# Attention over 16 images: the first half of O read key tile by key tile, the next image's X made before that half's results

## The diff under test

TensorE takes O's first query group with the key tile as the outer loop and the four chunks inside (`o_by_key`), for every image; V's low parts are waited for four at a time at first and then one by one, and the semaphore that frees V's tiles is raised in group 1 alone. DVE does `centre`, `split_x`, the four steps of the k row and the column sums in one go, then results 0 and 1 of group 0, the raw T sums, results 2 and 3, and the T splits.

```diff
--- before.py
+++ after.py
@@ -552,25 +552,24 @@
             def o_by_chunk(b, grp):
 
                 pe.wait_ge(s_ptlo, NT * b + HT * grp + HT)
-                steps = [(g, j) for g in range(KC) for j in range(NT)]
-                steps.remove((0, NT - 1))
-                steps.insert(2 * (NT - 1), (0, NT - 1))
-                for g, j in steps:
-                    if grp == 0 and g == 0:
-                        pe.wait_ge(s_vlo, NT * b + j + 1)
-                    last = o_step(grp, g, j)
-                    if j == NT - 1:
-                        last.then_inc(s_o, 1)
+                for g in range(KC):
+                    for j in range(NT):
+                        last = o_step(grp, g, j)
+                    last.then_inc(s_o, 1)
 
             def o_by_key(b, grp):
 
                 pe.wait_ge(s_ptlo, NT * b + HT * grp + HT)
                 for j in range(NT):
+                    if grp == 0 and j == 0:
+                        pe.wait_ge(s_vlo, NT * b + KC)
+                    elif grp == 0 and j >= KC:
+                        pe.wait_ge(s_vlo, NT * b + j + 1)
                     for g in range(KC):
                         last = o_step(grp, g, j)
                         if j == NT - 1:
                             last.then_inc(s_o, 1)
-                    if j < NT - 1:
+                    if grp == 1 and j < NT - 1:
                         last.then_inc(s_vfree, 1)
 
             def first_u(half, chunk):
@@ -606,7 +605,7 @@
                     first_scores(n)
                 for j in range(NT):
                     v_turn(0, j)
-                o_by_chunk(0, 0)
+                o_by_key(0, 0)
                 o_by_key(0, 1)
                 for n in s_prod:
                     pe.sem_inc(s_prod[n], PAIRS)
@@ -649,7 +648,7 @@
                 p4(b, PAIRS - 1)
                 for j in range(2, NT):
                     v_turn(b, j)
-                o_by_chunk(b, 0)
+                o_by_key(b, 0)
                 if has_next:
                     o_by_key(b, 1)
                 else:
@@ -1173,23 +1172,22 @@
 
             def finish(b, has_next):
 
-                result(b, 0, 0)
                 if has_next:
                     centre(b + 1)
+                    for k in range(KC):
+                        split_x(b + 1, k)
+                    for k in range(KC):
+                        add_kdot(b + 1, k, blocks_out[:])
+                    image_sums(b + 1, blocks_out[:])
+                result(b, 0, 0)
                 result(b, 0, 1)
                 if has_next:
-                    for k in range(KC):
-                        split_x(b + 1, k)
-                result(b, 0, 2)
-                if has_next:
-                    for k in range(KC):
-                        add_kdot(b + 1, k, blocks_out[:])
-                result(b, 0, 3)
-                if has_next:
-                    image_sums(b + 1, blocks_out[:])
                     for name in RIGHT:
                         for kk in range(KH):
                             raw_t(b + 1, kk, name)
+                result(b, 0, 2)
+                result(b, 0, 3)
+                if has_next:
                     for name in ("T1", "T3", "T2"):
                         for kk in range(KH):
                             split_t(b + 1, name, kk)
```

## The program it belongs to

```python
# x: (16, 512, 32, 32) float32, 32 groups
xn = group_norm(x, gn_gamma, gn_beta)
q = conv1x1(xn, wq, bq).reshape(B, C, H * W)
k = conv1x1(xn, wk, bk).reshape(B, C, H * W)
v = conv1x1(xn, wv, bv).reshape(B, C, H * W)
energy = jnp.einsum('bci,bcj->bij', q, k) * C ** -0.5
attn = jax.nn.softmax(energy, axis=-1)
out = jnp.einsum('bij,bcj->bci', attn, v).reshape(B, C, H, W)
return conv1x1(out, wp, bp) + x
```

## Where the time went without the edit

| | us |
|---|---|
| median of the timed runs | 2033.4 |
| the profiled execution, its time | 2033.84 |
| its span | 2032.0 |
| TensorE matmuls busy | 2013.3 (99%) |
| DVE busy | 1603.1 (79%) |
| ScalarE busy | 787.2 (39%) |
| granted TensorE clock, mean | 1.00 |
| one matmul 128x512, start to start, in O | 0.227 |
| first matmul of the first O group in the image shown | 993.30 |
| load of a `res` buffer, issue to landing, median of the run | 3.6 |
| the same in the image shown, least, median, most | 2.5, 3.2, 4.3 |

### Its profile

The page is one execution under the profiler, slowest core; times in us unless marked ns, Lnnn a source line. Parts: engine busy times, 40 slices in busy tenths (PEclk is TensorE's granted clock), DMA queues, the critical chain, the costliest instruction groups (busy, mean ns, idle before and its releaser), DMA issues.

```text
span 2032.0 us, 26835 instructions
## 1 busy us (share of the span) xinstructions
PE 2013.3 (99%) x8750; PEld 1638.7 (81%) x8750; DVE 1603.1 (79%) x2834; ACT 787.2 (39%) x1201; POOL 20.8 (1%) x41
## 2 busy tenths in 40 slices
PE   9999999999999999999999999999999999999999
PEld 5877887888878888888888878888788888888887
DVE  8578787878878788787887878778787887878872
ACT  3234425244343443424334253443434434244340
POOL 0000000000000000000000000000000000000000
PEclk9999999999999999999999999999999999999999
DMA  4453544536344363444635445364453635446243
GB/s 166 156 189 112 177 154 134 175 113 207 114 155 155 134 212 114 149 145 145 201 119 155 151 138 191 108 186 144 136 174 114 213 107 162 148 137 209 88 137 112
DMA packets 182600, 306.57 MB, mean 151 GB/s; under 512 B 16688, under 2 KB 147760, under 8 KB 174384
## 3 DMA queue, kind: packets, MB, share of 16 engines
q1 hardware_dynamic: 181184, 303.12, 45.1%
q10 hardware_dynamic: 1392, 3.15, 0.4%
HBM read 201.34 MB, written 104.86 MB: 151 GB/s over the span
## 4 chain that ended last, share of the span: by engine, by line
PE 82%; DVE 8%; DMA 4%; issue 2%; SPq 2%; ACT 2%; DVEq 0%; POOL 0%; ACTq 0%; POOLq 0%
PE ps L425 27%; PE ps L426 27%; PE ps L427 27%; DMA scratch<-blocks_out 3%; DVE blocks_out L1122 2%; SPq L314 1%; ACT up_hi L696 1%; DMA w_pt<-wp_t 1%; PE ps L673 1%; DVE blocks_in L1002 1%; DVE res L984 1%; DVE blocks_in L1014 1%; DVE blocks_in L1019 1%; DVE blocks_in L1008 0%; ACT res L734 0%
## 5 line engine op out<-in xcount | busy, mean ns | idle before, releaser
L425 PE MATMUL ps<-up_hi,tv_hi 128*128 128x512 f32 x1024 | 398.6, 389 | 2.6 <-DVE tv_lo L1133 2.6
L427 PE MATMUL ps<-up_hi,tv_lo 128*128 128x512 f32 x1024 | 398.4, 389 | 0.0
L426 PE MATMUL ps<-up_lo,tv_hi 128*128 128x512 f32 x1024 | 398.4, 389 | 0.0
L1122 DVE STREAM_TRANSPOSE blocks_out<-prob 128x1024 f32<-128x1024 f32 x128 | 159.4, 1246 | 106.4 <-DMA scratch<-blocks_out 102.8
L756 ACT ACTIVATE up_hi<-blocks_in 128x1024 fp32r<-128x1024 f32 x128 | 135.5, 1059 | 239.1 <-DMA blocks_in<-scratch 239.1
L425 PEld LDWEIGHTS ps<-up_hi,tv_hi 128*128 128x128 f32 x1024 | 192.2, 188 | 43.5 <-DVE tv_lo L1133 3.5
L426 PEld LDWEIGHTS ps<-up_lo,tv_hi 128*128 128x128 f32 x1024 | 192.2, 188 | 39.9
L427 PEld LDWEIGHTS ps<-up_hi,tv_lo 128*128 128x128 f32 x1024 | 192.2, 188 | 39.8
L425 PE MATMUL ps<-ms_hi,x_hi 128*128 128x512 f32 x512 | 200.7, 392 | 0.6
L746 ACT ACTIVATE prob<-ps,neg_shift 128x1024 f32<-128x1024 f32 x128 | 142.7, 1115 | 149.4 <-DVE neg_shift L1106 149.4
L425 PE MATMUL ps<-tv_hi,up_hi 128*128 128x512 f32 x480 | 190.2, 396 | 9.2 <-DVE up_lo L977 7.0
(11 more groups left out here) (161 smaller groups left out, 3328.0 us busy)
## 6 DMA issues: line engine op xcount, KB each, us to landing
scratch<-blocks_out SPq DMA_DIRECT2D x512, 128.0 KB, 2.8
blocks_in<-scratch SPq DMA_DIRECT2D x128, 512.0 KB, 3.3
x_in<-x SPq DMA_DIRECT2D x62, 512.0 KB, 5.4
res<-x SPq DMA_DIRECT2D x64, 256.0 KB, 3.6
blocks_in<-x SPq DMA_DIRECT2D x64, 256.0 KB, 3.6
out<-res SPq DMA_DIRECT2D x64, 256.0 KB, 2.8
out<-blocks_in SPq DMA_DIRECT2D x64, 256.0 KB, 2.5
ms_hi<-sum_parts SPq DMA_DIRECT2D x15, 1024.0 KB, 5.7
```

Of the source, the lines that this page charges most:

```text
L425: nc.tensor.matmul(acc, left_hi, right_hi, start=start, stop=False, skip_group_check=adds)
L426: nc.tensor.matmul(acc, left_hi, right_lo, start=False, stop=False, skip_group_check=adds)
L427: return nc.tensor.matmul(acc, left_lo, right_hi, start=False, stop=stop, skip_group_check=adds)
L1122: nc.vector.transpose(blocks_out[:].rearrange("p (q t a) -> p t q a", q=NQ, t=NT), prob[:, n % 2, :].rearrange("p (t q a) -> p t q a", q=N ...
```

## Measured

Run time went up by 2.1%.

The changed kernel takes 2076.88 us (median of 5 runs, 2073.81 to 2078.24) where the kernel before takes 2034.13 (median of 5, 2033.3 to 2035.31): 42.75 us slower, ratio 1.0206 with a 95% interval of 1.0192 to 1.022. The profiled execution took 2076.88 us with a span of 2075.0 us.

What follows compares the result with a forecast made beforehand. TensorE was taken to bound the kernel, busy 2013.3 us of a 2032.0 us span. Fifteen stalls of 3.5 us add 53 us, with nothing sure from the 2.6 us gain, giving 2085 us, range 2062 to 2102.

Steps and rivals of the forecast that it cites:

- Reading O key tile by key tile gains at most 2.6 us, the waits for V's low parts: In TensorE's O stage: reading by key tile removes waits on V's low parts, 2.6 us in the whole run, as a ceiling.
- DVE comes to result 0 only after X and its sums, 15.8 us behind rstd: On DVE at the image boundary: results follow the column sums, so result 0 is reached at about 1023.3, its store issued at 1024.1.
- The reload chain through two buffers and one queue ends after DVE has run out of other work: In res's in-order queue: chunk 3 lands near 1035.5, while DVE's raw T sums are done at 1030; result 3 ends at 1036.3.
- from the first store to the load behind it: In the issuing queue for res: 4.0 us from the store of chunk 0 to the load of chunk 2.
- The next link, load to load: In the issuing queue for res: 4.0 us from the load of chunk 2 to the load of chunk 3.
- The delay reaches TensorE through ScalarE's copy into `res`, at the fifth product of the next image's U stage: ScalarE's W21 copy ends near 1046.0; TensorE needs it at 1042.3 for the fifth U product and stalls about 3.5 us.
- Nothing in an image gives the stall back, so it counts fifteen times: On TensorE: no later slack in the image recovers the stall, so fifteen images with a next one cost 15 x 3.5 = 53 us.

## Afterwards

### Why the prediction was right

The prediction was 2085 us with a range of 2062 to 2102, by a chain of five steps; the kernel took 2076.88. The path of the delay was as predicted; one term of it was sized too large, and one term was left out. The main cause of the loss is that DVE, in its new order, stands 3.4 to 3.9 us at each of the 15 boundaries between images for the residual rows of chunk 3, which can be loaded only once chunk 1 has been stored from the same buffer. With nothing changed but the issue of both stores ahead of both reloads the kernel took 2036.41 us (ratio to before 1.0014, interval 1.0004 to 1.0024), and with results 2 and 3 moved behind the six splits of the T sums 2034.56 (1.0005, 0.9996 to 1.0015).

- **Reading O key tile by key tile gains at most 2.6 us, the waits for V's low parts.** Right as a ceiling. The waits went to 1.5 us in the changed kernel, and with the loss repaired by the later results the kernel is no faster than before. DVE's order alone, with O read as before, took 2071.84 us, so 38.2 us of the loss come without the new order of O. The last 5.0 us come only with both, and were traced in part; with the reload out of the way the new order of O costs nothing that can be measured (2034.56 against 2033.62). The halves hang together another way too, which the prediction did not say: the new order of O alone, with DVE's old order, took 2114.25 us in one run, since DVE then stands 7.1 to 7.6 us for chunk 0.
- **DVE comes to result 0 only after X and its sums, 15.8 us behind rstd.** Right: it starts at 1043.94, and DVE's first step of X, which waits for rstd, at 1028.09: 15.85.
- **The reload chain through two buffers and one queue ends after DVE has run out of other work.** Right. The step that was mis-sized is here: from the first store to the load behind it 4.0 us was taken from the kernel before, and it measured 2.7 (1044.72 to 1047.43). The next link, load to load, was taken as 4.0 and measured 4.04. So the load of chunk 3 was issued 1.2 us sooner than predicted. In the old place of the chain four loads of 256 KB were issued from 1003.51 on, just ahead of it, and 208 GB/s moved from 1006.8 to 1010.8; in its new place 97 GB/s moved from 1044.7 to 1047.4. That this traffic made the old link slower was not tested.
- **The delay reaches TensorE through ScalarE's copy into `res`, at the fifth product of the next image's U stage.** Right: 15 waits there, 33.4 us, 2.2 each where 3.5 was said. In the image shown the copy was predicted to end at 1066.57 (1046.0 in the time of the kernel before, plus the 20.57 us by which the first step of X starts later in the changed trace) and ended at 1065.23. The shorter link gives 1.2 of these 1.34 us; the rest is small terms that partly cancel.
- **Nothing in an image gives the stall back, so it counts fifteen times.** Right as to the waits: 33.1 us more for the copy, and 2.9 us for the low part of T in the first image, where DVE was later still.

The sum left one thing out: TensorE's busy time rose by 9.2 us. Part of it is that the first matmul after a stall shows 0.50 us where one in a run shows 0.39, some 1.6 us for fifteen. Part is the clock: behind the stalls of three images (near 177, 307 and 1322 us) the granted clock was at its lower level, 1.2 GHz, for seven to nine matmuls, which cost 1.4 to 1.6 us each time. The two come to some 6 of the 9.2 us; the rest was not traced. The two errors of the sum have opposite signs: 52.5 us of idle time were forecast and 33.8 measured, and no busy time was forecast where 9.2 was measured. That the total came within 8 us is in part luck.

The store of chunk 1, ready at 1045.35, went out at 1048.08 only, behind the load that waited ahead of it, and the swap of these two in the issuing queue gave 40.5 us. The Trainium skill ("DMA: Bandwidth & Descriptors", section "Anatomy of one DMA — SWDGE (gpsimd) path") says that DMA engines don't wait on semaphores, and that such a wait happens on the sequencer that issues, before dispatch. That section is on transfers issued by GpSimd; the trace of this case agrees for its own queue, which SyncE issues.

### What to carry to other kernels

Before a consumer is moved later, look at what its end releases. A result that is not urgent itself may free a buffer whose reload is waited for by the next result in the same in-order list. Here 3.7 us of other work between the two, or the stores issued ahead of the loads that wait, was worth 42 or 40 us in 2077. And two orders that belong together, of the producer and of the consumer, should be tried singly: the new order of O alone, with DVE's old one, cost 80 us.

### What the runs showed of the hardware

TensorE's clock fell after stalls that were short, and not after each. In the changed kernel the first image has two waits close together, 2.93 us before 171.51 and 2.58 us before 177.11. Windows of the clock around the second (the number before the last two is the granted clock):

```profile
177.00:178.00 1.00, 0.89 (x2) 0.80 (x3) 0.21 (x1) 0.06 (x1) 0.00 (x0) 0.50 0.99 245
178.00:179.00 1.00, 1.00 (x4) 0.71 (x4) 0.00 (x0) 0.00 (x0) 0.00 (x0) 0.50 0.98 365
179.00:180.00 1.00, 1.00 (x4) 0.80 (x3) 0.00 (x0) 0.00 (x0) 0.00 (x0) 0.52 1.11 365
180.00:181.00 1.00, 1.00 (x6) 0.81 (x5) 0.13 (x1) 0.69 (x1) 0.00 (x0) 1.00 0.96 352
```

At 0.50, that is 1.2 GHz, the matmuls there started 0.43 us apart (178.13, 178.56, 178.98) and not 0.227; seven of them took 3.02 us (177.11 to 180.13) in place of 1.59, 1.4 us more. It happened behind the waits of 3 of 15 images in the changed kernel, of 2.3 to 2.6 us, while another of 2.54 us (before 939.07) passed without it. In the other two images (waits of 2.28 us before 305.01 and 2.47 us before 1318.67) the matmuls first ran for some 1.3 us at full speed after the wait, and only then slowed down. With the new order of O alone, which has a wait of 1.0 us and one of 2.6 us in an image, it happened in 14 of 15, and the kernel took 14 us more than the 2100 forecast for it. The kernel before kept its full clock through its longest wait, 1.93 us before 126.03; with results 2 and 3 behind the T splits a wait of the same kind and length, 1.94 us before 123.33, was followed by such a stretch. The Trainium skill ("TensorE: Matmul & The Clock Gate", section "Wait — 56ns, not 53.3ns?") puts back-to-back matmuls of 512 columns at 426.7 ns from start to start at 1.2 GHz; the 0.43 us of this trace agrees.
